# An FFN product in seven half products per pair of row tiles (Strassen's scheme), with carried sums added on GpSimd

## The edit

The FFN product of batch 1 is computed per pair of row tiles. The two row tiles are the upper and lower half of a matrix A, cut in two again along the 2,048 inputs: A11, A12, A21, A22, each 128x1024. The weights are cut into four 1024x1024 blocks B11 to B22. Seven half products of 128x1024 by 1024x1024 replace the eight of the plain scheme (Winograd's form of Strassen's scheme). The operands on the left are A11, A12, A22 and four sums of them, S1 to S4, computed in f32 on VectorE, split into a high and a low part and transposed by DMA (`turn_operand`). The operands on the right are B11, B21, B22 and the sums T1, T3, T4 and a fourth one, written over B12; they are formed on the weights' bytes, two bytes at a time as 16-bit words (`pack_t`), during the first product of batch 1, and ScalarE turns them into fp8 (`t_convert`). Each half product fills two PSUM banks, and all eight banks are used. ScalarE copies the first one of a pair into a temporary, VectorE carries it on with two others, and GpSimd adds the carried sums into X. The factor of the inhibitory inputs moves from the weights to the normalized rows, in both batches.

```diff
@@ -38,7 +38,12 @@
     EXC = round(D * 0.8)
     INH = -4.0
     EPS = 1e-5
-    HS = 1024.0
+    HS = 128.0
+    KWS = 2.0 ** -6
+    TB = 16
+    H = D // 2
+    HU = H // P
+    PAIRS = MT // 2
     MAGIC = 1.5 * 2.0 ** 23
     QMAX = 255.0
...
+        kw_words = KW[:, :, :].bitcast(U16)
+        B11, B12 = (kw_words[:, 0:KH, i * W:(i + 1) * W] for i in range(2))
+        B21, B22 = (kw_words[:, KH:KT, i * W:(i + 1) * W] for i in range(2))
+        ring_near = XT[:, :, :, :, :, :].rearrange("p a c h t q -> p (a c h t q)")\
+            .rearrange("p (s n) -> p s n", n=2 * H)
+        T1B, T3B = (ring_near[:, 2 * i:2 * i + 2].rearrange("p s n -> p (s n)").bitcast(U16)
+                    .rearrange("p (t n) -> p t n", n=W) for i in range(2))
+        T4B = T3B
+        a2_bytes = A2[:, 0].rearrange("p t n -> p (t n)").bitcast(F8).rearrange("p (i t n) -> p i t n", i=2, n=H)
+        a1_flat = A1T[:, :, :, :].rearrange("p t m q -> p (t m q)")
+        T1W, T3W = a2_bytes[:, 0], a2_bytes[:, 1]
+        T4W = a1_flat[:, 0:2 * D].bitcast(F8).rearrange("p (t n) -> p t n", n=H)
+        ring_far = a1_flat[:, 4 * D:8 * D].bitcast(F16).rearrange("p (s n) -> p s n", n=2 * H)
+        ring = [ring_near[:, 0], ring_near[:, 1], ring_far[:, 0], ring_far[:, 1], ring_far[:, 2], ring_far[:, 3],
+                ring_near[:, 2], ring_near[:, 3]]
+        s_temp = a1_flat[:, 2 * D:4 * D].bitcast(F32).rearrange("p (i n) -> p i n", n=H)
+        norm = stage[:, :, :, :].rearrange("p s a n -> p (s a n)").rearrange("p (i n) -> p i n", n=H)
+        hls = [hl[:, :, :, :].rearrange("p a h n -> p (a h n)").rearrange("p (h n) -> p h n", n=H),
+               cq_near[:, :, :, :].rearrange("p s a n -> p (s a n)").bitcast(F16).rearrange("p (h n) -> p h n", n=H)]
...
@@ -218,9 +256,47 @@
         LO, HI = 2, MT - 2
-        def kw_factor(t):
-            return 1.0 if (t + 1) * P <= EXC else INH if t * P >= EXC else ksc[:, :]
+        OPERANDS = ("A11", "A12", "S2", "S1", "S3", "S4", "A22")
+        NOP = len(OPERANDS)
+        SRC_DONE = {"A11": 1, "A12": 3, "A21": 4, "A22": 6, "S1": 7, "S2": 8, "S3": 9, "S4": 10}
+        SRCS = 10
...
+            return i * TAKES + TAKEN[name][j]
+        def after_add(i, name, j):
+            return i * ADDS + ADDED[name][j]
+        def bank_of(i, k, j):
+            return BANKS[((i * NOP + k) * 2 + j) % 8]
+        def ready(i, k, j):
+            return (i * NOP + k) * 2 + j + 1
+        def source(k):
+            return {"A11": norm[:, 0], "A12": norm[:, 1], "A22": norm[:, 3], "S1": s_temp[:, 0],
+                    "S2": s_temp[:, 1], "S3": norm[:, 0], "S4": norm[:, 1]}[OPERANDS[k]]
...
-                sp.wait_ge(y_taken, g2(1, MT - 1, q) + 1)
-                sp.dma_start(out_t[1, MT - 1, :, cols], X[:, MT - 1, cols]).then_inc(out_stored[1], 16)
+            def turn_operand(n):
+                if n < SLOTS:
+                    if n < 2:
+                        sp.wait_ge(t_ready, 4)
+                    elif n < 6:
+                        sp.wait_ge(y_ready, a2_users_done(7))
+                    else:
+                        sp.wait_ge(t_ready, 16)
+                else:
+                    sp.wait_ge(s_ready, 2 * (n - SLOTS) + 2)
+                sp.wait_ge(s_lo, n + 1)
+                sp.dma_start_transpose(ring[n % SLOTS].rearrange("p (t c) -> p t c", c=P),
+                                       hls[n % 2].rearrange("p h n -> p (h n)")).then_inc(s_turned[n % 2], 16)
+            def store_half(m, cols, done, by=s_taken):
+                sp.wait_ge(by, done)
+                sp.dma_start(out_t[1, m, :, cols], X[:, m, cols]).then_inc(out_stored[m % 2], 16)
+            for k in range(NOP):
+                turn_operand(k)
+            for i in range(PAIRS):
+                for k in range(NOP):
+                    if i < PAIRS - 1:
+                        turn_operand((i + 1) * NOP + k)
+                    if k == 0 and i:
+                        store_half(2 * i - 1, slice(0, D), after_take(i - 1, "X21", 1))
+                    if k == 6 and i == PAIRS - 1:
+                        store_half(MT - 1, slice(H, D), after_add(i, "X22", 1), s_added)
+                    if k == 6:
+                        store_half(2 * i, slice(0, D), after_take(i, "X12", 1))
+            for j in range(2):
+                store_half(MT - 1, slice(j * W, (j + 1) * W), after_take(PAIRS - 1, "X21", j))
...
-                for p in range(2):
-                    rstd2(i * 2 + (MT + 2 + p), p, i * 8 + (at + 4 * p))
+            def add(i, name, kind, j):
+                r, h = int(name[1]) - 1, int(name[2]) - 1
+                c = h * H + j * W
+                xs = X[:, 2 * i + r, c:c + W]
+                gt(xs, xs, u_temp(kind, j), ALU.add).then_inc(s_added, 1)
+            for T in range(3):
+                rstd2(MT + T, T % 2, at + 4 * T)
+            for i in range(PAIRS):
+                for j in range(2):
+                    pool.wait_ge(s_copied, 2 * i + j + 1)
+                    add(i, "X11", 1, j)
+                if i == 0:
+                    rstd2(MT + 3, 1, at + 4 * 3)
+                for j in range(2):
+                    pool.wait_ge(s_taken, after_take(i, "U2", j))
+                    add(i, "X12", 2, j)
+                if i < PAIRS - 2:
+                    rstd2(MT + 2 * i + 4, 0, at + 4 * (2 * i + 4))
+                for j in range(2):
+                    pool.wait_ge(s_taken, after_take(i, "U3", j))
+                    add(i, "X22", 3, j)
+                    add(i, "X21", 3, j)
+                if i < PAIRS - 2:
+                    rstd2(MT + 2 * i + 5, 1, at + 4 * (2 * i + 5))
...
+            def operand_hi(n):
+                i, k = divmod(n, NOP)
+                act.wait_ge(s_src, src_of(i, OPERANDS[k]))
+                if n >= 2:
+                    act.wait_ge(s_turned[n % 2], 16 * (n // 2))
+                nc.scalar.activation(hls[n % 2][:, 0], source(k), ACT.Copy).then_inc(s_hi, 1)
+            def copy_first(i, j):
+                act.wait_ge(s_ready, ready(i, 0, j))
+                if i:
+                    act.wait_ge(s_added, after_add(i - 1, "X11", j))
+                    act.wait_ge(s_taken, after_take(i - 1, "U2", j))
+                else:
+                    act.wait_ge(y_ready, a2_users_done(7))
+                    act.wait_ge(*summed_up(7))
+                nc.scalar.activation(u_temp(1, j), bank_of(i, 0, j), ACT.Copy, scale=pc(AF)).then_inc(s_copied, 1)
+            words = [t.bitcast(U8) for t in (B12, T1B, T3B, T4B)]
+            every = range(KH // 2)
+            act.wait_ge(t_packed, 5)
+            act.wait_ge(y_ready, a2_users_done(6))
+            act.wait_ge(*summed_up(6))
+            t_convert(T1W, words[1], *every)
+            act.wait_ge(*a2(2 * NC * NG))
+            operand_hi(0)
+            t_convert(T3W, words[2], *every)
+            operand_hi(1)
+            act.wait_ge(t_packed, 7)
+            t_convert(kw_all[:, 0:KH, H:D], words[0], *every)
+            for n in range(2, NOP - 1):
+                operand_hi(n)
+            act.wait_ge(y_ready, a2_users_done(7))
+            for i in range(PAIRS):
+                for k in range(NOP):
+                    if k < 2:
+                        copy_first(i, k)
+                    if i == 0 and k < 2:
+                        t_convert(T4W, words[3], 2 * k, 2 * k + 1)
+                    if i == 0 and k == 1:
+                        operand_hi(NOP - 1)
+                        operand_hi(NOP)
+                    if i < PAIRS - 1 and (i or k):
+                        operand_hi((i + 1) * NOP + k)
...
@@ -716,6 +875,32 @@
                 product1(0, c, m)
                 if (c, m) in ((1, half - 1), (1, MT - 1)):
                     column_sums(0 if m < half else 1)
+            def product_s(i, k, j):
+                n = i * NOP + k
+                bank = bank_of(i, k, j)
+                rhs = (KW[:, 0:KH, 0:H], KW[:, KH:KT, 0:H], KW[:, 0:KH, H:D], T1W, T3W, KW[:, KH:KT, H:D], T4W)[k]
+                r = 2 * n + j
+                if r < 4:
+                    pe.wait_ge(y_taken, g1(1, NC - 1, 4 + r) + 1)
+                elif r < 8:
+                    pe.wait_ge(pre_ready, sum(PRES))
+                else:
+                    i0, k0 = divmod(n - 4, NOP)
+                    if k0 == 0:
+                        pe.wait_ge(s_copied, 2 * i0 + j + 1)
+                    else:
+                        pe.wait_ge(s_taken, after_take(i0, ("X11", "U2", "X22a", "U3", "X12", "X21")[k0 - 1], j))
+                if i == 0 and k in (2, 3, 4, 6):
+                    pe.wait_ge(t_ready, {2: 12, 3: 4, 4: 8, 6: 16}[k])
+                pe.wait_ge(s_turned[n % 2], 16 * (n // 2 + 1))
+                moved = ring[n % SLOTS].rearrange("p (h t c) -> p h t c", h=2, c=P)
+                for t in range(HU):
+                    for h in range(2):
+                        last = nc.tensor.matmul(bank, moved[:, h, t], rhs[:, t, j * W:(j + 1) * W],
```

(217 more changed lines are left out.)

55 lines of the change are left out of this document (30 added, 25 removed).

## The computation

```python
# x: (2, 1024, 2048) f32, ctx_4096: (2, 2048, 2048) f32, kernel: (2048, 2048) of 0 and 1
def fake_quant(x, scale, zp):
    q = jnp.clip(jnp.round(x / scale + zp), 0, 255)
    return (q - zp) * scale

def xattn(x1, x2):
    return jnp.matmul(fake_quant(x1, x1_scale, x1_zp), fake_quant(x2, x2_scale, x2_zp))

def ffn(x, kernel, scale):
    n = round(2048 * 0.8)
    x_ei = jnp.concatenate([x[..., :n], -4 * x[..., n:]], axis=-1)
    return scale * jnp.einsum('bsi,if->bsf', x_ei, kernel)

x = x + jnp.tanh(g_xattn) * xattn(layernorm(x), ctx_4096)
x = x + jnp.tanh(g_ffn) * ffn(layernorm(x), kernel, scale)
```

## The kernel as it stood

| | before |
|---|---|
| median of 3 runs | 736.22 us (735.29 to 737.52) |
| profiled execution, its own time | 738.03 us |
| its span | 736.2 us |
| granted TensorE clock, mean | 0.988 of full speed |
| PE busy | 699.1 us (95%) |
| VectorE (DVE) busy | 365.8 us (50%) |
| ScalarE (ACT) busy | 239.8 us (33%) |
| GpSimd (POOL) busy | 55.4 us (8%) |
| share of the chain of waits | PE 91%, DMA 6% |

### One profiled run, no edit

One profiled execution on the slowest core, in us unless ns is written; L12 is line 12 of the kernel. 1 busy time (PEld: TensorE's weight loads), 2 busy tenths in 40 slices (PEclk: granted clock), 3 DMA queues, 4 the chain that ended last, 5 costly groups with the idle time before them and its releaser, 6 DMA issues.

```text
span 736.2 us, 9194 instructions
## 1 busy us (share of the span) xinstructions
PE 699.1 (95%) x3411; PEld 323.4 (44%) x3411; DVE 365.8 (50%) x662; ACT 239.8 (33%) x266; POOL 55.4 (8%) x171
## 2 busy tenths in 40 slices
PE   0885999999999999999999999999999999999997
PEld 0642444444444444444444444444444444444443
DVE  3568443966554655655323566767432432432201
ACT  3642629945641443442104284401111101101000
POOL 1113000010110110110000000000010110110000
PEclk9996999999999999999999999999999999999999
DMA  7899879005583965966542463004242232232311
GB/s 284 256 336 233 211 280 327 16 1 86 143 215 101 226 163 127 222 164 170 122 136 85 102 229 115 1 0 69 47 108 48 74 105 45 78 103 39 88 57 58
DMA packets 126917, 96.98 MB, mean 132 GB/s; under 512 B 104224, under 2 KB 104224, under 8 KB 122912
## 3 DMA queue, kind: packets, MB, share of 16 engines
q1 hardware_dynamic: 124640, 90.20, 45.5%
q10 hardware_dynamic: 2240, 6.29, 2.3%
HBM read 54.53 MB, written 16.78 MB: 97 GB/s over the span
## 4 chain that ended last, share of the span: by engine, by line
PE 91%; DMA 6%; SPq 1%; ACT 1%; ACTq 0%; issue 0%; DVE 0%
PE Y L697 60%; PE Y L670 28%; DMA KW<-in_ctx 2%; PE corr L686 2%; DMA A1T<-XT 2%; DMA stage<-in_ctx 1%; DMA par<-in_L_xattn_x_zp 1%; SPq L251 0%; ACT XT L540 0%; SPq L264 0%; ACTq L577 0%; ACTq L480 0%; SPq L288 0%; ACT cq L501 0%; ACT XT L501 0%
## 5 line engine op out<-in xcount | busy, mean ns | idle before, releaser
L697 PE MATMUL Y<-KW,XT 128*128 128x512 fp8e4 x2048 | 443.3, 379 | 0.0
L697 PEld LDWEIGHTS Y<-KW,XT 128*128 128x128 f16 x2048 | 197.9, 98 | 238.0
L670 PE MATMUL Y<-A,A1T 128*128 128x512 bf16 x1024 | 227.6, 384 | 15.1 <-DMA A1T<-XT 13.1
L670 PEld LDWEIGHTS Y<-A,A1T 128*128 128x128 bf16 x1024 | 100.6, 99 | 139.6 <-issue 17.0
L926 DVE SCALAR_TENSOR_TENSOR X<-Y,par,X 128x512 f32<-128x512 f32 (+1 forms) x64 | 48.0, 750 | 207.2 <-PE Y L697 207.2
L565 ACT ACTIVATE hl<-X,w 128x512 f16<-128x512 f32 (+1 forms) x64 | 51.7, 809 | 230.3 <-DMA XT<-hl 143.0
L794 DVE BATCH_NORM_STATS2 bn<-X 128x6 f32<-128x512 f32 (+1 forms) x128 | 78.9, 678 | 2.0 <-issue 1.6
L919 DVE SCALAR_TENSOR_TENSOR X<-Y,par,X 128x512 f32<-128x512 f32 x64 | 47.3, 744 | 43.5 <-PE Y L670 43.5
L941 DVE TENSOR_TENSOR hl<-xn,hl 128x512 f16<-128x512 f32 x64 | 44.3, 692 | 44.4 <-ACT hl L565 42.9
L551 ACT ACTIVATE a<-uq,par 128x512 bf16<-128x512 uint8 x32 | 23.0, 720 | 129.1 <-DVE uq L827 123.8
L501 ACT ACTIVATE cq<-stage,par 128x1024 uint8<-128x1024 f32 x44 | 52.1, 1226 | 12.9 <-DVE A L861 11.3
(11 more groups left out here) (51 smaller groups left out, 167.5 us busy)
## 6 DMA issues: line engine op xcount, KB each, us to landing
stage<-in_ctx SPq DMA_DIRECT2D x44, 512.0 KB, 5.9
out<-X SPq DMA_DIRECT2D x15, 1024.0 KB, 4.5
X<-in_x SPq DMA_DIRECT2D x12, 1024.0 KB, 6.7
KW<-in_ctx SPq DMA_DIRECT2D x16, 512.0 KB, 5.7
X<-in_x ACTq DMA_DIRECT2D x4, 1024.0 KB, 9.6
KW<-in_L_ffn_kernel SPq DMA_DIRECT2D x2, 2048.0 KB, 11.4
stage<-in_ctx ACTq DMA_DIRECT2D x4, 512.0 KB, 8.2
XT<-hl SPq DMA_TRANSPOSE x64, 3.2
```

The lines of the kernel that those rows point to most:

```text
L670: last = nc.tensor.matmul(Y[y % 4][:, :], A1T[:, t, m, :], A2[:, C % 2, t, :], start=(t == 0), stop=(t == KT - 1))
L697: last = nc.tensor.matmul(Y[q % 4][:, :], XT[:, p, t // UK, h, t % UK, :], KW[:, t, q * W:(q + 1) * W], start=(t == 0 and h == 0), stop=(t ...
```

## Measured

The edit saved 2.7% of the run time.

| | before | after |
|---|---|---|
| median | 736.74 us (4 runs, 735.29 to 737.52) | 717.11 us (4 runs, 715.03 to 718.45) |
| ratio to before | 1 | 0.9733 (95% interval 0.9703 to 0.9763) |
| profiled execution: its own time, its span | 738.03, 736.2 us | 718.45, 716.6 us |
| last matmul of the first product begins | 510.7 us | 510.5 us |
| from there to the start of the last matmul | 221.4 us | 202.0 us |

The account below looks back on a forecast made before the run. The prediction took TensorE to bound the stretch: 736.2 us, less 27.7 for 128 matmuls, plus 9 of idling, gave 717.5; with 0.5 for small waits, 718 us, range 710 to 730.

Parts of the forecast that it names:

- The gain: FFN product of the second batch on TensorE: 128 matmuls fewer at 0.216 us each, 27.7 us less.
- The return: Between the end of the first product and the third half product: TensorE idles some 9 us in all.
- the chain: First operands of the new stage: sums, high part, low part and a wider transpose, about 1.4 + 1.3 + 5 us.
- The packing passes: During the first product: seven VectorE passes over 4,096 words per partition, 2 to 4 us each, four in the second chunk.
- The steady part: Each pair: 48.4 us on TensorE, 36 us on VectorE; operands come every 5 us against 6.9 us of use.
- The rival: Every pair: VectorE's fixed order of takes, operands and GpSimd waits holds TensorE 8 us, giving 750 us; slower 0.07.

## Review

### Why the prediction was right, and where one of its steps was not

The prediction said 718 us (710 to 730); measured were 717.1 us. Its terms, one by one:

- **The gain, 128 matmuls fewer at 0.216 us: right, and the main cause of the measured outcome.** TensorE set the end of the FFN stage before and sets it after. Between the end of the first product and the last matmul lie 202.0 us instead of 221.4. The proof is the kernel in which three pairs got a half product's 32 matmuls twice: 96 matmuls more cost 20.6 us (ratio to before 1.0013 against 0.9733; uncertain by some 2.7 us), which is 0.215 us each.
- **The return, 9 us of idling before the third half product: the size nearly right, the place and the make-up wrong.** This is the step that failed. The 9 us were one figure, not added up from the passes and the chain named beside it. In that stretch TensorE idled 1.34 + 0.55 = 1.9 us. The other 6.4 us came 30 us later in the profiled execution: 3.33 us of waiting before the seventh half product of the first pair, whose two banks were free only when VectorE had taken the third half product out of them (the carry, an addition to a temporary), and 3.1 us because the granted clock fell to 0.50 (1.2 GHz) behind that wait. Together 8.3 us; that this is close to 9 is luck, since the forecast had neither of the two larger parts in its sum.
- **Why the start was cheaper than forecast.** The packing passes were estimated at 2 to 4 us; the three with one input took 1.23 us and the four with two inputs 2.29 us, 12.8 us in all. In the second chunk of the first product, written to hold four of them, VectorE got through three, busy 24.3 of 27 us, and made up for it in the next, while TensorE had four banks to go on with and lost nothing. The wide transposes landed after 4.3 to 4.4 us (medians) where 5 were taken, and a high part took 1.05 us where 1.4 were taken. The 1.34 us wait goes back to ScalarE: VectorE stood 3.8 us until T3 was converted before it could pack T4, and made the second operand's low part behind that. This is read from the trace; no run changed that order.
- **What the later gap was.** Not one misplaced instruction: moving the late carry alone gave 718.0 us, with a gap of 4.0 us at the next half product (1.9 us of VectorE's delay there came from two GpSimd adds that now fell on its passes). Not the GpSimd adds in the changed kernel itself: moving all 32 to VectorE gave 718.6 us and a gap of 4.8 us. VectorE idled 5.7 us in front of the low part of the seventh operand, for which ScalarE had first to convert T4 (7.7 us), and then had the second pair's operands in its order before it freed banks. Letting it do statistics and takes in that idle time gave 711.9 us (ratio to before 0.9652) and no gap there; leaving ScalarE's conversion of T4 out gave 711.8 us (0.9649) and a gap of 0.7 us. The two runs change different engines and both remove some 6 us, by the ratios to before (0.9733 for the changed kernel).
- **The clock.** The prediction did not speak of it. With 16 needless matmuls put into the gap, the clock stayed at 1.00 and the kernel took 714.5 us, less than the 717.1 us of the kernel without them. The gap cost its own length and almost that much again in the profiled execution; in the kernel with 96 more matmuls the same gap of 3.33 us cost 1.3 us of clock.
- **The steady part: right.** Each pair takes 48.4 us on TensorE, without a gap in the second to the fourth. VectorE was forecast at 36 of 48.4 us and was busy 40.0 of 50 us between 590 and 640 us, which is 38.7 of 48.4. The rival, VectorE holding TensorE by 8 us in every pair, did not come about: it happened once, in the first pair, at the size of 6.4 us with the clock.

On the packing passes, the Trainium skill, page VectorE: DVE Perf Modes, section "Mode 2×_1P — pack two bf16 into one 32-bit read", has two 16-bit elements leave per cycle for two-input operations whose operands are contiguous. Its section "Specifications" gives the engine a clock of 0.96 GHz. By these figures 4,096 words would take 2.13 us, an estimate; the trace has 2.29 us, so it agrees but for 0.16 us a pass.

### What to carry to other kernels

Where TensorE is busy without a gap, fewer matmuls are worth their full time, even when the other engines get much more to do (64 us more on VectorE; of the 27.7 us that 128 matmuls are worth, 19.6 were left). What such a change costs is found at the seam between stages: follow, for each engine, what it does in its written order while it waits for another, and put work whose inputs are ready ahead of an instruction that waits. When a gap closes by moving one instruction and opens at the next, count how far the engine is behind, and look for where it idled before. A gap on TensorE can cost more than its length: behind that of 3.3 us the clock fell, behind those of 1.3 and 0.5 us it did not.

### What the hardware showed that was not expected

**How much of the clock a gap costs varies.** Behind the same 3.33 us gap the next 32 matmuls took 2.9 us more in the profiled execution of the changed kernel (9.98 against 7.07 us) and 1.3 us more in that of the kernel with 96 more matmuls. TensorE's timeline of the latter:

```profile
558.10 8.38 PE L901 MATMUL corr<-A1T,XT 128*128 128x512 fp8e4 x32 [3.33 <-DVE A L1358]
```

Behind the gap of 4.0 us (one carry moved) and that of 4.8 us (adds on VectorE) it was 1.7 us (8.77 against 7.07 us). The gaps of 1.3 and 0.5 us cost none. So the longer gap was not the dearer one, and one execution does not tell the price.

**GpSimd's adds and VectorE slow each other.** An add of 128x512 took 1.27 us on GpSimd (median), up to 2.26 us, against 0.68 us on VectorE. While GpSimd adds, VectorE's two-input passes from SBUF take up to 1.9 times as long. The kernel after, VectorE's timeline and then GpSimd's for the same stretch:

```profile
604.82 1.22 DVE L1344 TENSOR_TENSOR hl<-stage,hl 128x1024 f16<-128x1024 f32 x1 [1.12 <-ACT hl L767]
...
607.29 1.85 DVE L1339 TENSOR_TENSOR stage<-stage,A1T 128x1024 f32<-128x1024 f32 x1
610.26 2.32 DVE L1344 TENSOR_TENSOR cq<-stage,cq 128x1024 f16<-128x1024 f32 x1 [1.12 <-ACT cq L767]
...
613.82 1.20 DVE L1344 TENSOR_TENSOR hl<-stage,hl 128x1024 f16<-128x1024 f32 x1
```

```profile
606.79 6.91 POOL L565 TENSOR_TENSOR X<-X,A 128x512 f32<-128x512 f32 x4 [5.36 <-DVE A L1357]
```

Without adds on GpSimd all these low parts took at most 1.23 us; with them they took up to 2.32 us, while the takes, which have one input in PSUM, stayed at 0.68 to 0.75 us. The normalizing passes of 128x1024, with one input in SBUF, slowed as well: 0.81 us at most without the adds, up to 1.75 us with them. The Trainium skill, page SBUF — State Buffer, section "Who interferes with whom", says that a VectorE instruction with two SBUF inputs contends with a GpSimd instruction that reads SBUF, and one with at most one SBUF input outside the two-port modes does not. The trace agrees in both, by the low parts and by the takes. In the changed kernel it costs no time that can be seen, since TensorE has no gap behind the first pair.
